# A decoder layer on one core: a new order in the DMA queue, and the feed-forward products in split operands

### What does this kernel compute?

```python
# cross-attention: 32 query heads of 16, 8 key/value heads, 512 keys for each sequence
q, k, v = x @ Wq, ctx @ Wk, ctx @ Wv
out = softmax(q @ k.T * 16 ** -0.5) @ v @ Wo
x = layernorm(x + out)
# feed-forward: 3 experts (tanh, gelu, silu), all computed, two of them chosen for each sequence
pre = einsum('bsd,edf->ebsf', x, w1) + b1
act = stack([tanh(pre[0]), gelu(pre[1]), silu(pre[2])])
expert = einsum('ebsf,efd->ebsd', act, w2) + b2
scores = softmax(concat([x, mean|x|(text) / mean|x|(vision)]) @ gate_w + gate_b)
x = layernorm(x + sum over the 2 best of weight * expert)
```

### What does the change do?

In the queue, the queries' parts of head 0 go out one by one as they are made; `load_maxima(0)` moves ahead of the stores of heads 6 and 7 and of all weights, `load_maxima(1)` ahead of three small inputs; w1 and w2 are loaded expert by expert, one (1 MB) at the end of each head's turn. TensorE starts the first `row_scores` before the last matmul of the query projection, and VectorE weaves them in. In the feed-forward stage POOL splits each expert's matrix during the attention (`split_expert`); x2T and the activations are split too, and each fp32 matmul becomes three of fp32r operands. ScalarE makes each activation twice, once as fp32 and once as its high part; POOL subtracts. x2T as one fp32 tile, for the router, is the sum of its parts, made on POOL. The new tiles lie over ones no longer in use.

```diff
 # SyncE
-            sp.wait_ge(part3_done, 1)
-            store_queries(0)
-            store_queries(1)
+            for part, done in enumerate((part1_done, part2_done, part3_done)):
+                sp.wait_ge(done, 1)
+                store_part(0, part)
             sp.wait_ge(q_out[0], 3 * 16)
             load_queries(0)
+            store_queries(1)
             load_keys(sp, early, 1)
...
-            for kv in range(4, KVH):
+            for kv in range(4, 6):
+                store_queries(kv)
+            sp.wait_ge(zero_set, RING)
+            load_maxima(0)
+            for kv in range(6, KVH):
                 store_queries(kv)
             sp.dma_start(wo[:], A["wo"]).then_inc(wo_in, 16)
...
+            load_maxima(1)
             sp.dma_start(gate_r[:], A["gate_r"].partition_broadcast(P)).then_inc(small_in, 16)
             sp.dma_start(gate_b[:], A["gate_b"].partition_broadcast(P)).then_inc(small_in, 16)
             sp.dma_start(b2[:], A["b2"].partition_broadcast(P)).then_inc(small_in, 16)
-            sp.dma_start(w1[:], A["w1"]).then_inc(w1_in, 16)
-            sp.dma_start(w2[:], A["w2"]).then_inc(w2_in, 16)
-            sp.wait_ge(zero_set, RING)
-            load_maxima(0)
-            load_maxima(1)
...
                 load_keys(sp, early, kv)
                 load_queries(kv)
                 load_maxima(kv - 1)
+                load_expert(kv - RING)
             load_maxima(KVH - 1)
+            load_expert(KVH - RING)
 # POOL
+                nc.gpsimd.tensor_copy(hi, raw).then_inc(w_split, 1)
+                pool.wait_ge(w_split, 2 * n + 1)
+                nc.gpsimd.tensor_tensor(lo, raw, hi, ALU.subtract).then_inc(w_split, 1)
...
+            pool.wait_ge(rest_done, KD)
             for kv in range(1, KVH):
                 split_max(kv)
+                if kv >= RING:
+                    split_expert(kv - RING)
                 if kv + 2 < KVH:
                     pool.wait_ge(pv_ready, kv)
                     fill_v(kv + 2, (kv + 2) % RING)
+            split_expert(KVH - RING)
...
+                        nc.gpsimd.tensor_tensor(x2T[:, k, :], x2T_hi[:, k, :], x2T_lo[:, k, :], ALU.add
...
+                            nc.gpsimd.tensor_tensor(act_lo[e % 2][:, f, :], act_raw[e % 2][:, f, :],
+                                                    act_hi[e % 2][:, f, :], ALU.subtract).then_inc(act_low, 1)
 # ScalarE
-            for k in range(1, KD, 2):
+            for k in range(KD):
                 act.wait_ge(x2T_ready, k + 1)
-                nc.scalar.copy(x2T[:, k, :], banks[k]).then_inc(x2T_odd, 1)
+                nc.scalar.copy(x2T_hi[:, k, :], banks[k]).then_inc(x2T_split, 1)
...
-                    nc.scalar.activation(actT[e % 2][:, f, :], banks[f], func, bias=b1[:, e, f:f + 1]
+                    if e >= 2:
+                        act.wait_ge(moe_ready, TT * (e - 1))
+                    nc.scalar.activation(act_raw[e % 2][:, f, :], banks[f], func, bias=b1[:, e, f:f + 1])
+                    nc.scalar.activation(act_hi[e % 2][:, f, :], banks[f], func, bias=b1[:, e, f:f + 1]
                                          ).then_inc(act_done, 1)
 # VectorE
+            for j in range(KD - 1):
+                split_rest(j)
+                split_last(j)
+            row_max(0, 0, 0)
+            split_rest(KD - 1)
+            row_max(0, 0, 1)
+            split_last(KD - 1)
...
+            for k in range(KD):
+                dve.wait_ge(x2T_split, k + 1)
+                nc.vector.tensor_tensor(x2T_lo[:, k, :], banks[k], x2T_hi[:, k, :], ALU.subtract).then_inc(x2T_low, 1)
 # TensorE
+                    if j == KD - 1 and k == KD - 1:
+                        pe.wait_ge(rest_done, 2)
+                        row_scores(0, 0, 0, 1)
...
+                    for i, (w, x, ready) in enumerate(((w1_hi, x2T_hi, x2T_split), (w1_lo, x2T_hi, None),
+                                                       (w1_hi, x2T_lo, x2T_low))):
+                        for k in range(KD):
...
+                            ins = nc.tensor.matmul(banks[f], w[:, e, k, f * P:(f + 1) * P], x[:, k, :],
+                                                   start=i == 0 and k == 0, stop=i == 2 and k == KD - 1)
...
                     for f in range(KD):
-                        ins = nc.tensor.matmul(banks[4 + t], actT[e % 2][:, f, t * P:(t + 1) * P], w2[:, e, f, :],
-                                               start=f == 0, stop=f == KD - 1)
+                        for i, (a, w) in enumerate(((hi, w2_hi), (hi, w2_lo), (lo, w2_hi))):
+                            ins = nc.tensor.matmul(banks[4 + t], a[:, f, t * P:(t + 1) * P], w[:, e, f, :],
+                                                   start=f == 0 and i == 0, stop=f == KD - 1 and i == 2)
```

More of the change, by code:

```diff
@@ L74, in __init__ @@
     def __init__(self, nc, ctx):
+        self.space_at = -(-nc.sbuf_base // 32) * 32
         self.space = ctx.enter_context(nc.sbuf_tensor("early_space", [P, HG * T], F32))
@@ L88, in __init__ @@
         self.k_parts = ctx.enter_context(nc.sbuf_tensor("k_parts", [P, 3, CT], BF16))
+        self.v_tok_at = -(-nc.sbuf_base // 32) * 32
         self.v_tok = ctx.enter_context(nc.sbuf_tensor("v_tok", [P, CT // P, KVH, 2 * AD], F32))
@@ L1080, in attention_ffn_block, with over @@
     with ExitStack() as ctx:
+        home = {}
         def sb(name, shape, dt=F32):
+            home[name] = -(-nc.sbuf_base // 32) * 32
             return ctx.enter_context(nc.sbuf_tensor(name, shape, dt))
+        def over(name, at, shape):
+            return nc.alloc_sbuf_tensor_at(name, shape, F32R, offset=at)
         def sem(name):
@@ L1100, in attention_ffn_block @@
         w2 = sb("w2", [P, NE, KD, D])
+        w1_hi = sb("w1_hi", [P, NE, KD, D], F32R)
         b1 = sb("b1", [P, NE, KD])
@@ L1124, in attention_ffn_block @@
         attnT = x1T
-        x2T = attn
-        actT = [ctxT[:, :, 0:T], ctxT[:, :, T:2 * T]]
+        w1_lo, w2_lo = over("w1_lo", home["w1"], [P, NE, KD, D]), over("w2_lo", home["w2"], [P, NE, KD, D])
+        w2_hi = over("w2_hi", early.space_at, [P, NE, KD, D])
+        x2T = early.space[:, NE * KD * D:NE * KD * D + KD * T].rearrange("p (k t) -> p k t", k=KD)
+        x2T_hi, x2T_lo = over("x2T_hi", home["attn"], [P, KD, T]), over("x2T_lo", home["x1T"], [P, KD, T])
+        act_raw = [v_tok[:].rearrange("p c k d -> p (c k d)").rearrange("p (k t) -> p k t", k=KD), wo[:]]
+        act_lo = [over("act_lo0", early.v_tok_at, [P, KD, T]), over("act_lo1", home["wo"], [P, KD, T])]
+        act_hi = [over("act_hi0", home["probs"], [P, KD, T]), over("act_hi1", home["q_parts"], [P, KD, T])]
         bn6 = sb("bn6b", [P, TT, 6])
@@ L1146, in attention_ffn_block @@
         sel_b = sb("sel_b", [P, NB, 2, NE])
-        wo_in = sem("wo_in"); w1_in = sem("w1_in"); w2_in = sem("w2_in"); small_in = sem("small_in")
+        wo_in = sem("wo_in"); expert_in = [sem(f"expert_in{i}") for i in range(2 * NE)]; small_in = sem("small_in")
         q_out = [sem(f"q_out{i}") for i in range(2)]; max_in = sem("max_in"); zero_set = sem("zero_set"); out_done = sem("out_done2")
@@ L1162, in attention_ffn_block @@
         ln_step = sem("ln_step"); pow_done = sem("pow_done"); x2_done = sem("x2_done")
-        x2T_ready = sem("x2T_ready"); x2T_even = sem("x2T_even"); x2T_odd = sem("x2T_odd")
+        x2T_ready = sem("x2T_ready")
         asum_done = sem("asum_done"); str_ready = sem("str_ready"); lg_ready = sem("lg_ready")
@@ L1166, in attention_ffn_block @@
         chain = sem("chain"); pre_ready = sem("pre_ready"); act_done = sem("act_done")
+        x2T_split = sem("x2T_split"); x2T_low = sem("x2T_low"); x2T_done = sem("x2T_done"); w_split = sem("w_split")
+        act_low = sem("act_low")
         moe_ready = sem("moe_ready"); moe_done = sem("moe_done"); ln_done = sem("ln_done")
@@ L1175, in _, with store_part @@
             load_keys(sp, early, 0)
+            def store_part(kv, part):
+                j, half = kv // 2, slice(kv % 2 * REP * AD, (kv % 2 + 1) * REP * AD)
+                sp.dma_start(q_parts_d[kv, part].rearrange("d h t -> (d h) t"), q_parts[half, part, j]
+                             ).then_inc(q_out[kv % 2], 16)
             def store_queries(kv):
-                j, half = kv // 2, slice(kv % 2 * REP * AD, (kv % 2 + 1) * REP * AD)
                 for part in range(3):
-                    sp.dma_start(q_parts_d[kv, part].rearrange("d h t -> (d h) t"), q_parts[half, part, j]
-                                 ).then_inc(q_out[kv % 2], 16)
+                    store_part(kv, part)
             def load_queries(kv):
@@ L1219, in _, with load_expert @@
             sp.dma_start(b2[:], A["b2"].partition_broadcast(P)).then_inc(small_in, 16)
-            sp.dma_start(w1[:], A["w1"]).then_inc(w1_in, 16)
-            sp.dma_start(w2[:], A["w2"]).then_inc(w2_in, 16)
-            sp.wait_ge(zero_set, RING)
-            load_maxima(0)
-            load_maxima(1)
+            def load_expert(n):
+                e = n % NE
```

(72 more changed lines are left out.)

### What does the profiler show before the change?

How to read it: one execution, slowest core, us unless ns; L and a number is a source line. 1 busy time by engine, 2 the same in 40 slices (tenths; PEclk the granted TensorE clock), 3 DMA queues, 4 the chain that set the end, 5 groups by cost and what they waited for, 6 DMA issues and landing times. The chain is left out here.

```text
span 1082.2 us, 18799 instructions
## 1 busy us (share of the span) xinstructions
PE 992.7 (92%) x5746; PEld 704.3 (65%) x5746; DVE 819.4 (76%) x1336; ACT 612.2 (57%) x1052; POOL 422.1 (39%) x335
## 2 busy tenths in 40 slices
PE   5589999999999999999999999999984599989997
PEld 4467877878778787787878778787750133335443
DVE  6898888979989897998999889887645378623424
ACT  4687667586675757757576775864330267730210
POOL 1046546545554663564555455455620011000001
PEclk9899999999999999999999999999995599999999
DMA  5645534534434444444354344361026311000001
GB/s 180 216 141 155 165 115 140 163 122 151 149 132 136 144 157 136 138 143 152 119 165 154 115 148 146 125 244 47 3 88 210 166 46 45 24 1 1 0 1 39
DMA packets 43967, 127.71 MB, mean 118 GB/s; under 512 B 7360, under 2 KB 10016, under 8 KB 43296
## 3 DMA queue, kind: packets, MB, share of 16 engines
q1 hardware_dynamic: 43936, 127.32, 35.7%
HBM read 123.40 MB, written 3.80 MB: 118 GB/s over the span
## 5 line engine op out<-in xcount | busy, mean ns | idle before, releaser
L884 PE MATMUL proj_ps<-h_hi,w_hi 128*128 128x512 f32 x568 | 229.3, 404 | 0.6 <-DVE w_lo L644 0.6
L654 DVE SCALAR_TENSOR_TENSOR conv_acc<-proj_ps,conv_w,conv_acc 128x510 f32<-128x510 f32 (+2 forms) x237 | 176.7, 746 | 61.3 <-ACT conv_acc L429 37.7
L884 PE MATMUL proj_ps<-h_hi,w_lo 128*128 128x512 f32 x568 | 222.0, 391 | 0.0
L884 PE MATMUL proj_ps<-h_lo,w_hi 128*128 128x512 f32 x568 | 221.5, 390 | 0.0
L354 POOL TENSOR_TENSOR y_tmp<-y_tmp,gate 128x512 f32<-128x512 f32 x64 | 130.2, 2035 | 224.4 <-DVE y_tmp L693 224.4
L429 ACT ACTIVATE conv_acc<-proj_ps,conv_b,conv_w 128x512 f32<-128x512 f32 x79 | 61.3, 777 | 162.4 <-PE proj_ps L884 162.0
L644 DVE TENSOR_TENSOR w_lo<-w_raw,w_hi 128x512 fp32r<-128x512 f32 x144 | 136.6, 970 | 13.0 <-ACT w_hi L421 13.0
L884 PEld LDWEIGHTS proj_ps<-h_hi,w_lo 128*128 128x128 f32 x568 | 106.6, 188 | 23.7
L884 PEld LDWEIGHTS proj_ps<-h_hi,w_hi 128*128 128x128 f32 x568 | 106.7, 188 | 22.6 <-DVE h_lo L639 1.4
L884 PEld LDWEIGHTS proj_ps<-h_lo,w_hi 128*128 128x128 f32 x568 | 107.0, 188 | 20.2
L1357 DVE TENSOR_REDUCE nmax<-max_ps 128x1 f32<-128x512 f32 x128 | 82.8, 687 | 43.9 <-PE max_ps L1510 43.2
(11 more groups left out here) (250 smaller groups left out, 1613.3 us busy)
## 6 DMA issues: line engine op xcount, KB each, us to landing
w_raw<-in_w_main SPq DMA_DIRECT2D x72, 512.0 KB, 3.3
m_mat<-acs_rows SPq DMA_DIRECT2D x64, 512.0 KB, 5.2
wo_raw<-in_w_out SPq DMA_DIRECT2D x32, 512.0 KB, 3.4
off_mat<-exp_acs SPq DMA_DIRECT2D x64, 256.0 KB, 4.3
w<-in_w SPq DMA_DIRECT2D x2, 3072.0 KB, 15.8
early_space<-in_ctxT SPq DMA_DIRECT2D x1, 2048.0 KB, 8.9
k_st<-k_parts_d SPq DMA_DIRECT2D x48, 32.0 KB, 1.8
q_parts_d<-q_parts SPq DMA_DIRECT2D x24, 64.0 KB, 2.0
```

Of the source, the lines that this page charges most:

```text
L654: ins = nc.vector.scalar_tensor_tensor(acc[:, :, k:], src[:, :, :SEQ - k], conv_w[:, col, KC - 1 - k], acc[:, :, k:], ALU.mult, ALU.add)
L884: ins = nc.tensor.matmul(ps[:], w[:, n % WR, k, :], h[:, k, :], start=k == 0 and i == 0, stop=k == KD - 1 and i == 2)
```

### How long did it take before?

| | before |
|---|---|
| time, median of 3 runs (lowest to highest) | 1084.18 us (1079.92 to 1084.53) |
| profiled execution: its own time, its span | 1084.24 us, 1082.2 us |
| busy over the span: PE, DVE, ACT, POOL | 992.7, 819.4, 612.2, 422.1 us |
| 815 to 830 us: PE busy, granted clock, DMA share | 10.40 us of 15, 0.50, 0.57 |
| 830 to 845 us: PE busy, granted clock, DMA share, rate | 0.00 us of 15, 0.50, 0.93, 383 GB/s |
| 900 to 930 us: PE, DVE, ACT, POOL busy, clock | 30.00, 24.94, 20.65, 3.87 us of 30, 1.00 |
| 1035 to 1050 us: PE busy, DVE busy, clock | 15.00, 0.75 us of 15, 1.00 |

### What was expected?

The queue was taken to set the time at the attention's start and TensorE to limit the feed-forward stage. The sum 1084.2 - 22.5 - 17 + 5 gave about 1050 us, range 1040 to 1062.

### Did it help?

Run time went down by 2.8%.

The changed kernel takes 1052.26 us (median of 4 runs, 1050.93 to 1053.05) against 1082.05 us before (4 runs, 1079.89 to 1084.53). The ratio is 0.9723, with a 95% interval of 0.9693 to 0.9753. The profiled executions have spans of 1050.4 and 1082.2 us.

A forecast was written before the change was run, and what follows sets the result against it.

The forecast's parts named there:

- The stall at the start: Attention's start: first head's row maxima, queued behind wo, small inputs and 6 MB of weights, would come sooner; -22.5 us.
- The earlier stores and the woven row maxima: Attention's start: row maxima ready about half a microsecond earlier, still paced by VectorE's 16 reductions.
- the clock would recover as late after the start as before: After the attention's start: the clock's recovery would be no earlier than before, so it gives nothing.
- The fp32 products against three split ones: Feed-forward stage, TensorE the limit: 96 products at 0.87 us become 288 at 0.23 us; -17 us.
- The costs inside that stage: Feed-forward stage: serial split of x2T (+1 us), doubled activations (+1 us) and some wait at restart.
- The doubled activations behind the router's exponent: Feed-forward stage: making activations twice after the router's exponent would cost +1 us.
- Splitting x2T: Feed-forward stage: the split of x2T is serial and would cost +1 us.
- The attention's new work: Attention heads: POOL's expert split fits a head; one megabyte per head ahead of the next keys and queries; 3 us in all.
- The strongest way to no gain: POOL's half-speed splits (20 us), transfers delaying loads (15 us), feed-forward clock fall (5 us): 1085 us; chance of the same time 0.02.

### Why was the prediction right?

The main cause of the measured outcome is the order in the DMA queue: the first head's row maxima no longer stand behind 6 MB of weights and the smaller inputs. TensorE's wait before the first scores fell from 23.25 to 0.84 us, and the way from the attention's start to them from 58.34 to 34.08 us. With the queue's new order alone, and the feed-forward stage as before, the kernel took 1065.37 us, 18.5 us under the kernel before, which took 1083.9 us beside it. The split products are the second cause: with them as well the kernel takes 1052.26 us, 13.1 us less.

- **The stall at the start**, forecast as -22.5 us, was -24.3 us. The mechanism was right: with the weights put back just ahead of the maxima, nothing else, the first scores came 13.7 us later again. The other 10.6 us are the stores, wo and the small inputs that also stood ahead: in the kernel before, the first weight was issued 8.9 us later, counted from the attention's start, than in that run, and the scores followed it 1.6 us later still. That is read from the traces; no run moved them alone. The earlier stores and the woven row maxima were mis-sized: the maxima's rows ended 1.85 us earlier from the attention's start (29.93 us instead of 31.78), not 0.5 us. That the clock would recover as late after the start as before held: it rose to 1.00 some 11 us after the first scores, and 10 us after them in the kernel before.
- **The fp32 products against three split ones**, forecast as 96 x 0.87 us against 288 x 0.23 us, or -17 us, with 2 us against it. The stage and the end behind it gave 14.9 us. The rates held: eight fp32 products take 6.87 us at full clock, 0.86 us each, and the 24 split ones in their place 5.57 us, 0.70 us for three. For 96 products that makes 15.6 us.
- **The costs inside that stage** were not the ones named. The doubled activations behind the router's exponent, put at 1 us, did not hold TensorE: its next products started at 987.46 us, when those before them ended. Splitting x2T, put at 1 us, cost 0.6 us, seen between the attention and the stage's first matmul. Not in the sum was the clock: with the granted clock at 0.50 for the first 5.5 us, the stage's first 24 split products took 8.31 us, 2.74 us more than at full clock. But the kernel before lost 1.93 us at the same place (8.80 us against 6.87), so the change itself pays only the 0.8 us between them.
- **The attention's new work**, forecast as 3 us, cost 5.3 us, nearly all of it by the queue and not by POOL. POOL split an expert in 6.4 us, within a head, and with no splits at all the heads were only 0.7 us shorter. With no expert loads among the heads, and the splits in place, they were 5.1 us shorter. The forecast saw the megabyte ahead of the next keys, but took it for a delay in transfer alone; it also lengthened a closed loop, where the expert's issue in the one queue, 0.46 us between the maxima and the queries, counts in every head that has one. With the expert issued behind the queries, the heads gave back 2.5 of the 5.3 us. About 1 us lies between the first two heads, which stay at 14.9 to 15.3 us however the experts are placed: there three small inputs stand behind the second head's maxima, and their issues, 1.4 us, lie on the chain of waits. No run moved them.
- **The strongest way to no gain**, POOL at half speed and 3 us for each transfer, did not come about: POOL's subtraction of 2048 columns took 4.54 us, 1.13 us for each 512, less than the 1.35 us assumed, and the heads with a transfer lost about 1 us each.

The total came as near as it did partly by luck. -34 us was forecast from a start of 1084.2 us (the first three runs of the kernel before; with a fourth their median is 1082.05), and the median moved by -29.8 us, to 2.3 us above the forecast time. The start gave 1.8 us more than its term and the heads cost 2.3 us more than theirs, which nearly cancel; the 1 us for the activations that did not come stands against the 0.8 us of the clock that was not in the sum.

### What carries over to other kernels?

A queue that issues in program order is a resource with its own critical path: put a few kilobytes that an engine waits for ahead of every megabyte that nobody needs yet, and look again for which stage inherits those megabytes. Spreading them over a loop was not free here, because the loop waited for the queue; half of the cost came back when they stood right behind the loads that close the loop, and not ahead of them. Three products of split operands beat one fp32 product where the measured distance of their starts (three times 0.23 us against 0.86 us) says so, and where the splitting finds an engine with room in an earlier stage.

### What did the runs show of the hardware?

The same code met two clocks. In the profiled execution of the changed kernel the granted clock was at 0.50 (1.2 GHz) when the feed-forward stage began; with the expert issued behind the queries, it stayed at 1.00 (2.4 GHz) over the same products. TensorE had done the same little in the layer norm before: it was busy for 3.1 of the last 6 us in the first and for 2.7 of the last 5.7 us in the second. The windows, first of the changed kernel and then of the other (PE, PEld, DVE, ACT, POOL busy, granted clock, DMA share, GB/s):

```profile
967.00:972.40 5.40, 5.30 (x13) 4.22 (x14) 3.99 (x5) 0.68 (x2) 5.01 (x4) 0.50 0.02 5
```

```profile
964.70:970.40 5.70, 5.66 (x25) 4.59 (x26) 3.93 (x4) 0.62 (x2) 5.06 (x4) 1.00 0.01 4
```

The first 24 products took 8.31 us in the first and 5.81 us in the second:

```profile
964.74 5.81 PE max_ps L1711 x24
```

The whole stage took 74.75 and 72.23 us, so the 2.5 us between these two executions are the clock's. Both are one execution each, and why the clock differed is not shown; in the kernel before and in the other two experiments too the clock was 0.50 within the stage's first microsecond. When two single profiles are compared, such a difference has to be taken out first.

The second surprise: while POOL subtracts two tiles of SBUF, a VectorE operation of four elements in each partition waits for it. VectorE's timeline, and POOL's, in the router of the changed kernel:

```profile
986.20 0.17 DVE L1515 TENSOR_SCALAR keep<-sel 128x4 f32<-128x4 f32 x1
986.41 1.29 DVE L1516 TENSOR_TENSOR sel<-sel,keep 128x4 f32<-128x4 f32 x1
987.74 1.23 DVE L1517 TENSOR_TENSOR sel<-keep,sel 128x4 f32<-128x4 f32 x1
```

```profile
986.38 5.07 POOL L1325 TENSOR_TENSOR act_lo<-v_tok,act_hi 128x512 fp32r<-128x512 f32 x4 [14.29 <-ACT act_hi L1389]
```

Operations of 0.17 us took 1.0 to 1.3 us, five of them, each with two inputs in SBUF; here they were off the path, since TensorE came for the result 4.5 us later. The Trainium skill says in "SBUF — State Buffer", section "SBUF: two separate sides", that a VectorE operation with two SBUF inputs and a GpSimd operation that reads SBUF share one pair of ports, held by whoever starts first for the whole instruction; the trace agrees. VectorE's row maxima, which read PSUM, were not slowed by POOL's splits: 686 ns on the mean with them, 687 ns before.
